# The first feed-forward of a two-layer attention kernel as one run of 44 steps, with the next layer's rows normalised inside it, and layer 1's projections in another order

### What does this kernel compute?

```python
x = x + xattn0(layernorm(x), ctx, ctx)       # 16 heads, softmax over 64 keys
x = x + ffn0(layernorm(x))                   # gated, 8 experts of width 176, top 2
x = x + xattn1(layernorm(x), ctx, ctx)
x = x + ffn1(layernorm(x))                   # gelu, 8 experts of width 512, top 2, with biases

def ffn0(x):                                 # every expert on every token, weighed by the gate
    gating = one_hot(top2(x @ w_gate)) * softmax(top2)
    hidden = silu(einsum('bsd,edm->ebsm', x, w_g)) * einsum('bsd,edm->ebsm', x, w_u)
    return einsum('bse,ebsd->bsd', gating, einsum('ebsm,emd->ebsd', hidden, w_d))
```

### What does the change do?

The first feed-forward is written out as one run of 44 steps on every engine. The drain between steps 21 and 22 is gone: the down product goes on three steps behind without a break, the residual of groups 0, 1 and 2 is added by DVE four steps after the group's last step, and the copies `carry_wait` are gone. POOL computes the group's `rstds` at the sixth step after it and normalises its four tiles for layer 1 in the four steps behind; `fx` has four slots in layer 1, so no group waits for another's transpose. Only group 3 is normalised behind the run. Keys of groups 0 and 1 are projected in the last two rounds of the run, keys of 2 and 3 right behind it, and then values and queries alternate; values of parts 6 and 7 are projected inside step -3 of the attention.

```diff
-        fx = carve([2, G * P], F32)
+        fx = carve([GROUPS, G * P], F32)
+        VALUES_AT = ((0,), (1,), (2, 3), (4, 5))
 ...
 # PE, experts0
-                for i in range(GROUPS // 2):
-                    for k in range(K0 + LAG0):
-                        n = K0 * i + k
-                        if k < K0:
+                for n in range(N0 + LAG0):
+                    if n < N0:
...
-                        elif i == 0 and k < K0 + 2:
-                            gate_up(n)
-                        if k >= LAG0:
-                            j = k - LAG0
-                            pe.wait_ge(q["lo"], K0 * i + (j + 1))
-                            if j == 0:
-                                pe.wait_ge(q["res"], 2 * i + 1)
+                    elif n > N0:
+                        project_keys(1, n - N0 - 1)
+                    if n >= LAG0:
+                        j = n - LAG0
+                        pe.wait_ge(q["lo"], j + 1)
+                        g, f = divmod(j, STEPS0)
+                        if f == 0 and g >= 2:
+                            pe.wait_ge(q["res"], g)
+                        down(ps[:, 6 + g % 2, :], ...)
 # PE, project_keys
+                if l == 1 and g < 2:
+                    pe.wait_ge(F[0]["gt"], N0 - 1 + g)
 # PE, attention
+                            if l == 1 and t == -1:
+                                pe.wait_ge(KV["v_lo"], 4 * GROUPS * 2)
...
+                    if l == 1 and t == -3:
+                        project_values(1, 6)
+                        project_values(1, 7)
 # PE, after experts0 (ACT and DVE in the same order)
+            project_keys(1, 2)
+            project_keys(1, 3)
+            pe.wait_ge(F[0]["res"], GROUPS)
+            turn_queries(1, 0)
             for g in range(GROUPS):
-                project_keys(1, g)
-                project_values(1, 2 * g)
-                project_values(1, 2 * g + 1)
+                project_values(1, VALUES_AT[g][0])
                 if g == 0:
                     pe.wait_ge(F[0]["res"], GROUPS + 1)
-                turn_queries(1, g)
-                if g > 0:
-                    project_queries(1, g - 1)
-            project_queries(1, GROUPS - 1)
+                project_queries(1, g)
+                for j in VALUES_AT[g][1:]:
+                    project_values(1, j)
+                if g + 1 < GROUPS:
+                    turn_queries(1, g + 1)
 # POOL, experts0
-            with pool.Fori(0, GROUPS // 2) as i:
-                for k in range(2 * STEPS0):
-                    n = 2 * STEPS0 * i + k
+            for n in range(N0):
...
-                    if k == STEPS0 + 5:
-                        rstds(8 * i, G, 8 * i + 2 * TILES)
-                rstds(8 * i + 4, G, 8 * i + (2 * TILES + 4))
-            pool.wait_ge(s["rs"], 3 * TILES)
-            for g in range(GROUPS):
-                queries_normalise(1, g)
+                g, k = divmod(n - 6, STEPS0)
+                if g >= 1 and k == 0:
+                    rstds(G * (g - 1), G, G * (g - 1) + 2 * TILES)
+                if g >= 1 and 1 <= k <= G:
+                    row_normalise(1, G * (g - 1) + k - 1)
+            rstds(TILES - G, G, 3 * TILES - G)
+            for t in range(TILES - G, TILES):
+                row_normalise(1, t)
 # DVE, experts0
-                        if k == STEPS0 + 4:
-                            residual0(i, 0)
-                    residual0(i, 1)
+                    if n > STEPS0 and (n - 4) % STEPS0 == 0:
+                        residual0(n // STEPS0 - 1)
...
 # DVE, after experts0
+            keys_low(1, 0)
+            keys_low(1, 1)
+            residual0(GROUPS - 1)
+            keys_low(1, 2)
+            keys_low(1, 3)
```

More of the change, by code:

```diff
@@ L49 @@
 STEPS1 = M1 // P
+N0 = 4 * STEPS0
+K0 = 2 * STEPS0
+LAG0 = 3
 G = 4
@@ L156, in build @@
         w_stage0 = [w12_flat[:, :].bitcast(F32)[:, n * HID0:(n + 1) * HID0] for n in range(3)]
-        area = sb("area", [P, 12400], F32)
+        area = sb("area", [P, 13136], F32)
         used = [0]
@@ L164, in carve @@
             used[0] += n
-            assert used[0] <= 12400, used
+            assert used[0] <= 13136, used
             if dt != F32:
@@ L274, in part_ranked, with row_slot @@
             return part_chosen(t - 1)
+        def row_slot(l, g):
+            return g if l else g % 2
         def value_parts(j, h2):
@@ L431, in step @@
                     T = TILES * l + t
+                    if l == 1 and t == -3:
+                        values_high(1, 6)
+                        values_high(1, 7)
                     if alive(t + 1):
@@ L514, in experts0 @@
                 q = F[0]
-                with act.Fori(0, GROUPS // 2) as i:
-                    for k in range(2 * STEPS0 + 1):
-                        n = 2 * STEPS0 * i + k
[L518 to L534, removed]
+                for n in range(N0 + 1):
+                    if n < N0:
+                        act.wait_ge(q["up"], n + 1)
+                        positive_wait(act, q["gt"], n - 3)
+                        nc.scalar.activation(act_f[:, n % 4, :], ps[:, n % 2, :], ACT.Silu, scale=1 / WSCALE).then_inc(q["act"], 1)
+                    if n >= 1:
+                        act.wait_ge(q["gt"], n)
+                        positive_wait(act, q["down"], n - 4)
+                        nc.scalar.activation(hid[:, (n - 1) % 4, 0, :], gated[:, (n - 1) % 4, :], ACT.Copy).then_inc(q["hi"], 1)
+                    if n % K0 in CHUNK_STEPS:
+                        c = 4 * (n // K0) + CHUNK_STEPS.index(n % K0)
+                        act.wait_ge((s["ch_in0"], s["ch_in1"])[c % 2], 16 * (c // 2 + 1))
+                        nc.scalar.activation(w12[:, 0, c, :], w_stage[:, c % 2, :], ACT.Copy, scale=WSCALE).then_inc(s["ch_hi"], 1)
             def experts1():
@@ L610, in _ @@
                 keys_high(1, g)
-                values_high(1, 2 * g)
-                values_high(1, 2 * g + 1)
+            act.wait_ge(F[0]["res"], GROUPS)
+            turned_queries(1, 0)
+            for g in range(GROUPS):
+                values_high(1, VALUES_AT[g][0])
                 if g == 0:
                     act.wait_ge(F[0]["res"], GROUPS + 1)
-                turned_queries(1, g)
-                if g > 0:
-                    queries_high(1, g - 1)
-            queries_high(1, GROUPS - 1)
+                queries_high(1, g)
+                for j in VALUES_AT[g][1:]:
+                    values_high(1, j)
+                if g + 1 < GROUPS:
+                    turned_queries(1, g + 1)
             attention(1)
@@ L641, in rstds, with row_normalise, queries_normalise @@
                                         minus_half[:, 0:1].broadcast_to([P, width]), ALU.pow).then_inc(s["rs"], width)
-            def queries_normalise(l, g):
-                positive_wait(pool, KV["xt_ps"], GROUPS * l + g - 1)
-                pool.wait_ge(s["rs"], 2 * l * TILES + G * (g + 1))
+            def row_normalise(l, t):
+                pool.wait_ge(s["rs"], 2 * l * TILES + G * (t // G + 1))
+                nc.gpsimd.tensor_scalar(fx[:, row_slot(l, t // G), (t % G) * P:(t % G + 1) * P], x[:, t, :], mv[:, t, 0:1], rstd[:, t:t + 1],
+                                        ALU.subtract, ALU.mult).then_inc(KV["xh"], 1)
+            def queries_normalise(g):
+                positive_wait(pool, KV["xt_ps"], g - 1)
                 for t in range(G * g, G * g + G):
-                    nc.gpsimd.tensor_scalar(fx[:, g % 2, (t % G) * P:(t % G + 1) * P], x[:, t, :], mv[:, t, 0:1], rstd[:, t:t + 1],
-                                            ALU.subtract, ALU.mult).then_inc(KV["xh"], 1)
+                    row_normalise(0, t)
             def attention(l):
@@ L714, in _ @@
                 rstds(G * g, G, G * g, g % 2 * G)
-                queries_normalise(0, g)
+                queries_normalise(g)
             attention(0)
@@ L720, in _ @@
             q = F[0]
-            with pool.Fori(0, GROUPS // 2) as i:
-                for k in range(2 * STEPS0):
[L723 to L726, removed]
-                    if k == STEPS0 + 5:
-                        rstds(8 * i, G, 8 * i + 2 * TILES)
-                rstds(8 * i + 4, G, 8 * i + (2 * TILES + 4))
-            pool.wait_ge(s["rs"], 3 * TILES)
-            for g in range(GROUPS):
-                queries_normalise(1, g)
+            for n in range(N0):
+                pool.wait_ge(q["hi"], n + 1)
+                nc.gpsimd.tensor_tensor(hid[:, n % 4, 1, :], gated[:, n % 4, :], hid[:, n % 4, 0, :],
+                                        ALU.subtract).then_inc(q["lo"], 1)
+                g, k = divmod(n - 6, STEPS0)
[6 more added lines that the diff above has]
+                row_normalise(1, t)
             pool.wait_ge(s["init"], 16 * (5 + FILLS + 1))
@@ L748, in _ @@
         def _(dve):
-            def carry_wait():
-                nc.vector.tensor_copy(wait_carrier[:, 1:2], wait_carrier[:, 0:1])
             def spread(t, slot):
@@ L875, in step @@
```

(81 more changed lines are left out.)

### Where does the old version spend its time?

One profiled execution on the slowest core, in us unless ns is written; L12 is line 12 of the kernel. 1 busy time (PEld: TensorE's weight loads), 2 busy tenths in 40 slices (PEclk: granted clock), 3 DMA queues, 4 the chain that ended last, 5 costly groups with the idle time before them and its releaser, 6 DMA issues.

```text
span 487.8 us, 13009 instructions
## 1 busy us (share of the span) xinstructions
PE 372.7 (76%) x4474; PEld 262.2 (54%) x4474; DVE 352.4 (72%) x1023; ACT 268.5 (55%) x593; POOL 271.2 (56%) x342
## 2 busy tenths in 40 slices
PE   5677888887579997999857798798642199999920
PEld 3444565555336664565544466566531178888910
DVE  5785787896877786678646468979856079999906
ACT  3374766875156553565447467776611166667604
POOL 7950576774575564445683044467757506667750
PEclk9798978997599999999979579988755579999975
DMA  7286980000001111110001300000001222332127
GB/s 199 53 244 192 385 303 3 3 3 2 1 0 46 51 45 37 44 44 1 1 17 28 46 1 3 2 14 30 30 22 48 70 56 85 87 89 88 46 65 232
DMA packets 30837, 33.15 MB, mean 68 GB/s; under 512 B 3908, under 2 KB 22606, under 8 KB 30776
## 3 DMA queue, kind: packets, MB, share of 16 engines
q1 hardware_dynamic: 27692, 26.11, 18.4%
q0 software_dynamic: 2496, 5.18, 3.1%
q10 hardware_dynamic: 588, 1.05, 0.6%
HBM read 15.22 MB, written 15.01 MB: 62 GB/s over the span
## 4 chain that ended last, share of the span: by engine, by line
PE 38%; issue 18%; POOL 16%; DVE 15%; ACT 7%; DMA 4%; SPq 1%; POOLq 1%; ACTq 0%; DVEq 0%
PE ps L1244 7%; PE ps L1246 6%; PE ps L1245 6%; POOL area L725 5%; PE ps L1330 4%; POOL expert_sums L743 4%; POOL sorted_rows L697 3%; PE ps L1406 3%; DVE area L923 2%; PE ps L1361 2%; PE ps L1288 2%; ACT vals L405 2%; PE ps L1306 1%; DVE area L899 1%; DMA keys<-expert_sums 1%
## 5 line engine op out<-in xcount | busy, mean ns | idle before, releaser
L725 POOL TENSOR_TENSOR area<-area 128x512 f16<-128x512 f32 x44 | 51.0, 1159 | 42.7 <-ACT area L528 42.7
L743 POOL DMA_INDIRECT expert_sums<-area x46 | 49.5, 1075 | 35.8 <-ACT area L549 23.8
L1244 PE MATMUL ps<-area,w 128*128 128x512 f16 (+1 forms) x180 | 60.7, 337 | 8.0 <-DVE area L1129 6.6
L1244 PE MATMUL ps<-w,area 128*128 128x128 f16 (+1 forms) x360 | 63.7, 219 | 1.9 <-POOL area L725 1.9
L1245 PE MATMUL ps<-w,area 128*128 128x128 f16 (+1 forms) x360 | 63.6, 219 | 0.0
L1246 PE MATMUL ps<-w,area 128*128 128x128 f16 (+1 forms) x360 | 63.6, 219 | 0.0
L1245 PE MATMUL ps<-area,w 128*128 128x512 f16 (+1 forms) x180 | 60.6, 337 | 0.0
L1246 PE MATMUL ps<-area,w 128*128 128x512 f16 (+1 forms) x180 | 60.5, 336 | 0.0
L923 DVE TENSOR_REDUCE area<-ps 128x8 f32<-128x512 f32 x64 | 41.1, 685 | 16.6 <-PE ps L1406 16.4
L522 ACT ACTIVATE area<-ps 128x512 f32<-128x512 f32 x44 | 26.0, 597 | 38.7 <-PE ps L1541 38.2
L1330 PE MATMUL ps<-ident,area 128*128 128x128 f32 x256 | 45.0, 329 | 1.1 <-ACT area L455 0.6
(11 more groups left out here) (227 smaller groups left out, 1069.7 us busy)
## 6 DMA issues: line engine op xcount, KB each, us to landing
sorted_rows<-filler_rows SPq DMA_DIRECT2D x16, 528.0 KB, 6.1
w_stage<-in_L_ffn_W SPq DMA_DIRECT2D x8, 512.0 KB, 4.0
w<-sorted_rows SPq DMA_DIRECT2D x23, 132.0 KB
keys<-area SPq DMA_DIRECT2D x32, 48.0 KB
area<-in_ctx SPq DMA_DIRECT2D x4, 256.0 KB, 4.3
x_res<-in_x SPq DMA_DIRECT2D x4, 256.0 KB, 5.7
keys<-expert_sums SPq DMA_DIRECT2D x4, 256.0 KB, 5.4
keys<-expert_sums ACTq DMA_DIRECT2D x4, 256.0 KB, 6.0
```

The costliest lines, as they stand in the source:

```text
L725: nc.gpsimd.tensor_tensor(hid[:, k % 4, 1, :], gated[:, k % 4, :], hid[:, k % 4, 0, :], ALU.subtract).then_inc(q["lo"], 1)
L743: nc.gpsimd.indirect_dma_start(out=expert_sums, out_offset=bass.IndirectOffsetOnAxis(ap=to_row[:, j, h:h + 1], axis=0), in_=ys[:, j % 4, h ...
L1244: pe.matmul(dst, lhs[0], rhs[0], start=start, stop=False, **kw)
```

### What were the times without the change?

| | before |
|---|---|
| device time, median of 3 | 490.0 us (lowest 489.93) |
| profiled execution, its own time | 489.63 us |
| profiled execution, span | 487.8 us |
| mean granted clock of PE | 0.856 |
| PE busy | 372.7 us (76%) |
| DVE busy | 352.4 us (72%) |
| POOL busy | 271.2 us (56%) |
| ACT busy | 268.5 us (55%) |

### What was predicted before the run?

PE was taken to bound the 44 steps, with idle time in the middle drain and behind the steps to remove: 490.0 - 5.3 + 0.7 - 12.8 + 1.5 = 474.1 us, predicted as 474 with a range of 468 to 481.

### What happened to the run time?

Faster: a run takes 3.0% less time than it did.

The changed kernel takes 475.3 us (median of 8) against 490.7 us, a ratio of 0.970 with a 95% interval of 0.968 to 0.972. Its profiled execution took 475.56 us, with a span of 473.8 us. The ratio is of fast runs alone: one of the eight times before is 850.8 us, and the other seven have a median of 490.0 us, the value that the forecast started from.

A forecast was written before the change was run, and what follows sets the result against it.

The forecast's parts named there:

- The middle drain: Middle of the 44 steps: steps 20 to 24 take 13.99 us where the steady pace costs 8.72, so 5.3 us go.
- One residual more inside the steps: Inside the steps: one more residual holds DVE, and so PE, for an estimated 0.7 us.
- POOL's twelve tiles inside the steps: Inside the steps: a tile's 0.78 us fits beside POOL's 1.16 us in a 2.18 us step, costing PE nothing.
- The stretch behind the steps: Last residual to layer 1's first scores: queries ready some 11 us after it, keys' DMAs binding about equally; 12.8 us less.
- Values 6 and 7 inside the attention's ramp: Layer 1's attention ramp: the values moved into it give back about 1.5 us.
- The clock as the whole story: Rival in the experiments, at both PE waits: the gain came from PE's clock, which fell behind each; 8 us or more.
- The way in which the gain could have stayed away: Inside and behind the steps: twelve steps lose 0.5 us each, first scores wait until 262; 486 us, 0.11 for within 2%.

### Why was the prediction right?

The main cause: the same work runs with less idle time on PE. 5.5 us come from the middle of the feed-forward, where PE no longer drains and waits for DVE's residual, and 11.3 us from the stretch between the last step and layer 1's attention; about 1.7 us are given back elsewhere. 474 us was forecast, and 475.3 was measured against 490.7. That two waits go is what the runs show. That the sum came within 1.3 us is in part luck: the second wait gave 1.5 us less than forecast and 1.1 us were lost where nothing was forecast, while a loss of 1.5 us in the attention's ramp (from the first to the sixth maxima of its scores) did not appear in the total.

- **The middle drain, forecast 5.3 us.** The four steps around it (20 to 24, by the starts of POOL's low parts) took 13.99 us before and 8.51 after: 5.5 us. With the drain alone put back in the written-out code, the four steps take 12.22 us and PE is idle for 2.98 us, so 3.7 us are the drain's own. Another 1.2 us is PE's granted clock: with PE kept busy by unread matmuls in the old kernel's drain, the clock stayed at 1.00 instead of 0.66 and the four steps took 12.75 us. The 0.5 us left between 12.75 and 12.22 is DVE's two small copies or the loops of ACT, DVE and POOL; no run tells them apart.
- **One residual more inside the steps, forecast 0.7 us lost.** Steps 24 to 43 became 1.0 us longer. A residual delays two low parts by 0.46 and 0.05 us (2.64 and 2.23 us after the one before instead of 2.18). The other half is the tiles on POOL, at the end: with all tiles put back behind the steps this stretch took 42.01 us instead of 42.52. POOL's last low part started at 237.77 though ACT's copy for it had ended at 237.21, because a tile was being normalised.
- **POOL's twelve tiles inside the steps, forecast to cost PE nothing: they cost next to nothing.** Steps 5 to 20 took 33.42 and 33.43 us. With all tiles put back behind the steps, the run from step 5 to step 43 was 0.5 us shorter (83.95 against 84.46), and from step 5 to the last residual it was 0.2 us shorter (86.49 against 86.69).
- **The stretch behind the steps, forecast 12.8 us: the mis-sized term.** From the last residual to the first scores it shrank from 25.17 to 14.17 us, 11.0 us. The step that failed is that the queries would be ready 11 us after the residual and the keys' DMAs bind about equally. The queries took 14.1 us. They go through one PSUM bank: PE projects a group, ACT and DVE copy it, and only then may PE project the next. DVE's copies of the queries in the changed kernel:

```profile
244.34 0.75 DVE L855 SCALAR_TENSOR_TENSOR q_T<-ps,bias,q_T 128x512 f16<-128x512 f32 x1 [0.22 <-ACT q_T L426]
247.10 0.75 DVE L855 SCALAR_TENSOR_TENSOR q_T<-ps,bias,q_T 128x512 f16<-128x512 f32 x1 [0.91 <-ACT q_T L426]
249.85 0.75 DVE L855 SCALAR_TENSOR_TENSOR q_T<-ps,bias,q_T 128x512 f16<-128x512 f32 x1 [0.86 <-ACT q_T L426]
253.37 0.75 DVE L855 SCALAR_TENSOR_TENSOR q_T<-ps,bias,q_T 128x512 f16<-128x512 f32 x1 [0.66 <-ACT q_T L426]
```

They start 2.76 us apart; the fourth is held up by a value part on PE and ACT. That chain is read from the timelines and the kernel; no run gave the queries a second bank. POOL's last tile was done at 246.75, three microseconds before PE transposed it. The 16 DMAs that the first scores need had been issued by about 250.3 (half of the 23.45 us that SP took over all 32 from 238.60), and the scores' last wait was for DVE's query copy. When they landed, which the forecast put some 2 us behind the last issue, no row shows.
- **What the two causes of that stretch are worth, not told apart in the forecast.** With all 16 tiles normalised behind the steps again, the kernel took 482.9 us; with the old order of projections (keys, values and queries group by group) again, 480.3 us. The first makes PE wait 5.70 us for the first four tiles; the second puts all keys and values ahead of the last queries. Each undone alone lengthens the stretch by 7.6 and 5.4 us, both together by 10.8. So neither is the whole cause. 1.9 us of the old stretch were PE's clock: with PE kept busy in the wait before the first transpose, transpose to first scores took 16.19 us instead of 18.05.
- **Values 6 and 7 inside the attention's ramp, forecast 1.5 us lost: not seen in the total, and not told apart.** The ramp took 21.31 us against 21.71. But PE's clock stands at 0.50 for 10 of these us after and for about 16 before. Where the values are moved in and the clock stands low for about 17 us (all tiles normalised behind the steps), the ramp takes 23.80 us; where they are not and it stands low for about 20 (the kernel before with PE kept busy), 23.15. So a shorter stretch at the low clock may hide a loss about as large as forecast; no run moved the values alone.
- **Not forecast: 1.1 us lost deep in the attention.** Between the tenth and eleventh maxima (6.43 us after, 5.75 before) PE's clock stands at 0.58 from 298 to 302 us; before it held 1.00 and 0.98 through the same work and fell 2.7 us later. It is seen in the profiles of the changed kernel and of the one with the drain back, not in the other five. The code there is the same in all seven; why the clock falls earlier stays open.
- **The clock as the whole story is ruled out.** Filling both waits of the old kernel with unread matmuls, which kept the clock at 1.00, gave 2.7 us of 15.
- **The way in which the gain could have stayed away** (POOL's tiles beside DVE's work stretch both engines by 0.5 us in each of twelve steps, and the keys' DMAs hold the first scores, 486 us) did not come about: contention is there, but in single instructions, as told at the end.

### What carries over to other kernels?

A loop body that ends by draining a pipeline costs its refilling and whatever an in-order engine does before it takes up the next step; put the group's closing work a few steps later and the pipeline stays full. Work for the next stage fits nearly free of charge (0.2 us for twelve tiles here) into the idle time of an engine that doesn't bound this stage. Ask when the next stage's first group is ready, and not only its last: with all tiles normalised behind the steps, the first group's rows were what PE waited for, 5.70 us long. When the first thing that binds is gone, ask what chain is left (here, by the timelines, a single accumulator bank between three engines) before sizing the gain by the next obvious wait.

### What did the runs show of the hardware?

In the drain, a little idle time more cost more than itself: PE ran on at 1.00 behind 2.98 us of idleness, and at 0.66 for three microseconds behind 3.40 us. The length of one wait doesn't settle it, though. Deep in layer 1's attention PE waits for 1.72 us in the changed kernel (to 298.83) and for as long in the kernel before (to 314.13), in front of the same work. The windows behind the two waits, after and before:

```profile
298.00:302.00 4.00, 3.17 (x37) 2.00 (x38) 3.24 (x10) 2.02 (x5) 0.55 (x1) 0.58 0.00 2
313.00:317.00 4.00, 2.54 (x56) 1.89 (x57) 3.80 (x14) 1.93 (x6) 0.67 (x2) 0.98 0.00 0
```

The clock fell at once in one and held in the other. The Trainium skill, page "TensorE: Matmul & The Clock Gate", section "What's actually happening", says that the granted clock is set by how busy PE has been of late and has two levels; this case's matmuls of 512 columns, 0.38 and 0.63 us long, agree.

POOL and DVE held each other up in a single place. First the timeline of DVE in the changed kernel, where DVE computes the low part of a weight chunk from two SBUF operands:

```profile
205.38 0.80 DVE L1141 SCALAR_TENSOR_TENSOR w<-w_stage,w 128x512 f16<-128x512 f32 x1
...
207.43 1.66 DVE L1141 SCALAR_TENSOR_TENSOR w<-w_stage,w 128x512 f16<-128x512 f32 x1
```

And the timeline of POOL at the same time:

```profile
207.38 1.16 POOL L734 TENSOR_TENSOR area<-area 128x512 f16<-128x512 f32 x1
208.53 1.23 POOL L653 TENSOR_SCALAR area<-x_res,mean_var,rstd 128x128 f32<-128x128 f32 x1
209.73 1.15 POOL L734 TENSOR_TENSOR area<-area 128x512 f16<-128x512 f32 x1
210.88 0.79 POOL L653 TENSOR_SCALAR area<-x_res,mean_var,rstd 128x128 f32<-128x128 f32 x1
```

DVE's 1.66 us begin just behind POOL's start and end 0.55 us behind POOL's end, and then POOL's next instruction takes 1.23 us instead of 0.79. The Trainium skill, page "SBUF — State Buffer", section "Who interferes with whom", says that a DVE instruction with two SBUF inputs and a GpSimd instruction that reads SBUF shut each other out, while one with at most one SBUF input, outside DVE's two-port modes, does not contend. The trace agrees: DVE's products, which read PSUM and one SBUF operand, stay at 0.69 us or less beside POOL. Of the 16 such DVE instructions in the steps this is the only one beyond 0.94 us; before, two took 1.30 and 1.33. That fits with the twelve tiles more on POOL costing the steps so little.
